# Attention A's front in a four-layer kernel: three projections, selection, the fourth projection, then the first scores; the value tile filled by ScalarE

### What is the reference?

```python
q_geo = _rope(_split_heads(x @ Wq_geo.T, H))      # q_sem, k_sem: the same without _rope
k_geo = _rope(_split_heads(x @ Wk_geo.T, H))
v = _split_heads(x @ Wv.T, H)
q = jnp.concatenate([q_sem, q_geo], axis=-1)
k = jnp.concatenate([k_sem, k_geo], axis=-1)
scores = jnp.einsum('bhqd,bhkd->bhqk', q, k) * scale
scores = jnp.where(causal, scores, jnp.finfo(jnp.float32).min)
attn = jax.nn.softmax(scores, axis=-1)
out = jnp.einsum('bhqk,bhkd->bhqd', attn, v)      # then @ Wo.T, and x = x + ...
```

### Which lines change?

Four things move. (1) The fill of `vg` with zeros goes from GpSimd to ScalarE, and GpSimd's fill with ones stands later, behind its selection tiles. (2) TensorE's order becomes: projections 0, 1, 2, selection, projection 3, then scores with the value products between them. (3) VectorE rotates all four groups in one run before the first row maximum; only the last low part stands behind it. ScalarE's copies follow that order. (4) The raw output weights `woa` are loaded into `att` instead of `U`, so the low part of `woa` can be made after the last keys; the wait for it moves from `exps` to `normalise`. Banks are changed to fit: the fourth projection takes 2 and 3, the values 0 and 1.

```diff
-        wqk_raw, wv_raw, woa_raw = U[:, 0:1024], U[:, 1536:2048], U[:, 8704:9216]
+        wqk_raw, wv_raw = U[:, 0:1024], U[:, 1536:2048]
+        woa_raw = att[:, 0:KD, :].rearrange("p k c -> p (k c)")
...
-        V_BANKS, OUT_BANKS = [2, 3], [4, 5]
-        PJ_BANKS = ((2, 3), (4, 5), (2, 3), (0, 1))
+        V_BANKS, OUT_BANKS = [0, 1], [4, 5]
+        PJ_BANKS = ((2, 3), (4, 5), (2, 3), (2, 3))
...
             pool.memset(kpair[:, :, :, :], 0.0).then_inc(kpair_zero, 1)
-            pool.memset(vg[:, :, :, :], 0.0).then_inc(vg_pad, 1)
-            pool.wait_ge(vg_pad, 1)
-            pool.memset(vg[:, :, :, DH:DH + 1], 1.0).then_inc(vg_pad, 1)
             pool.wait_ge(half_set, 3)
...
+            pool.wait_ge(vg_pad, 1)
+            pool.memset(vg[:, :, :, DH:DH + 1], 1.0).then_inc(vg_pad, 1)
             pool.wait_ge(pj_lo, 2)
             pool.wait_ge(wa_hi, 1)
...
             stack_keys(1)
+            stack_keys(2)
+            stack_keys(3)
             pool.wait_ge(wa_hi, 2)
...
-            stack_keys(2)
-            stack_keys(3)
...
+            act.activation(vg[:, :, :, :].rearrange("p t h d -> p (t h d)"), zero[:, :].broadcast_to([P, TB * H * 2 * DH]),
+                           ACT.Copy).then_inc(vg_pad, 1)
             act.wait_ge(wqk_in[0], 16)
...
             parts_high(0)
+            parts_high(1)
             select_out(0)
-            parts_high(1)
+            parts_high(2)
             select_out(1)
-            parts_high(2)
-            sum_weights(0)
+            parts_high(3)
             act.wait_ge(vg_pad, 2)
             values_copied(0)
+            sum_weights(0)
+            values_copied(1)
             max_out(0)
-            parts_high(3)
-            values_copied(1)
...
-            for g in (1, 2):
+            for g in (1, 2, 3):
                 rotate_plain(g)
                 rotate_low(g - 1)
                 rotate_swapped(g)
...
             for n in range(STEPS):
                 row_max(n)
                 if n == 0:
-                    rotate_low(2)
+                    rotate_low(3)
                 if n % PIECE == PIECE - 1:
                     split_max(n // PIECE)
-                if n == 1:
-                    rotate_plain(3)
-                    rotate_swapped(3)
-                    rotate_low(3)
...
                 if g == 3:
-                    pe.wait_ge(sel_out, 6)
+                    pe.wait_ge(pj_t, 6)
...
                 if i == 0:
-                    pe.wait_ge(pj_t, 6)
+                    pe.wait_ge(sel_out, 4)
                     pe.wait_ge(wa_lo, 1)
+                else:
+                    pe.wait_ge(sel_out, 6)
...
-                        pe.wait_ge(v_out, 1)
+                        pe.wait_ge(v_out, 2)
...
             project_parts(0)
             project_parts(1)
+            project_parts(2)
             select()
-            project_parts(2)
+            project_parts(3)
             scores1(0)
+            project_tokens(0)
             scores1(1)
-            project_parts(3)
-            project_tokens(0)
+            project_tokens(1)
             scores1(2)
             transpose_max(0)
             scores1(3)
-            project_tokens(1)
```

More of the change, by code:

```diff
@@ L605, in exps @@
                         elif k == 1:
-                            act.wait_ge(wa_lo, 2)
                             for q in range(1, NG):
@@ L897, in normalise @@
                     dve.wait_ge(att_set, k)
+                else:
+                    dve.wait_ge(wa_lo, 2)
                 dve.reciprocal(rden[:, :, :], ot[:, :, :, DH:DH + 1].rearrange("p t g o -> p t (g o)")).then_inc(den_inv, 1)
```

### Where does the old version spend its time?

How to read it: one execution, slowest core, us unless ns; L and a number is a source line. 1 busy time by engine, 2 the same in 40 slices (tenths; PEclk the granted TensorE clock), 3 DMA queues, 4 the chain that set the end, 5 groups by cost and what they waited for, 6 DMA issues and landing times.

```text
span 291.9 us, 4854 instructions; the slowest of 8 cores (288.9 to 291.9 us)
## 1 busy us (share of the span) xinstructions
PE 256.2 (88%) x1649; PEld 217.1 (74%) x1649; DVE 213.3 (73%) x512; ACT 158.1 (54%) x321; POOL 140.7 (48%) x151
## 2 busy tenths in 40 slices
PE   8797699999877996797997996998969989898895
PEld 6475587666565886696996895997958979797784
DVE  6869679676758998656969589488695894947554
ACT  5544238787631442257767383484753757756242
POOL 9632921001402097818684594583956838171400
PEclk9998979999999997999999896899978999999999
DMA  6918462000030514300005002040030000000001
GB/s 150 280 64 157 68 144 72 1 1 2 0 128 0 156 32 152 113 2 0 0 3 162 0 13 116 0 157 7 2 126 1 3 0 0 2 0 0 2 0 37
DMA packets 7399, 15.72 MB, mean 54 GB/s; under 512 B 1168, under 2 KB 4112, under 8 KB 7376
## 3 DMA queue, kind: packets, MB, share of 16 engines
q1 hardware_dynamic: 7376, 15.42, 19.1%
HBM read 12.80 MB, written 0.26 MB: 45 GB/s over the span
## 4 chain that ended last, share of the span: by engine, by line
PE 50%; DVE 23%; POOL 11%; issue 10%; ACT 4%; DVEq 0%; POOLq 0%; ACTq 0%
PE psum L1572 9%; PE psum L1194 7%; PE psum L1421 5%; PE psum L1285 4%; PE psum L1225 3%; PE psum L1598 3%; PE psum L1324 3%; DVE attn L1018 3%; PE psum L1304 3%; DVE kst L1025 3%; PE psum L1434 2%; POOL ninv L488 2%; POOL kvinv L484 2%; DVE qinv L1040 2%; DVE xn L799 1%
## 5 line engine op out<-in xcount | busy, mean ns | idle before, releaser
L688 ACT ACTIVATE relu<-psum,bias,scale 128x256 f32<-128x256 f32 x64 | 31.8, 568 | 7.1 <-PE psum L1559 5.4
L445 POOL TENSOR_TENSOR w_lo<-w_raw,w_hi 128x512 fp32r<-128x512 f32 (+1 forms) x24 | 29.3, 1233 | 11.9 <-DVE w_hi L958 11.9
L1572 PE MATMUL psum<-attn,vsb 128*128 128x256 f32 x128 | 34.7, 421 | 0.0
L873 DVE CUSTOM_DVE_ANT_0 xn<-psum,maskrow 128x512 f32<-128x512 f32 (+1 forms) x64 | 27.5, 485 | 6.2 <-PE psum L1285 5.9
L1018 DVE TENSOR_TENSOR attn<-relu 128x512 f32<-128x512 f32 x32 | 27.6, 869 | 4.2 <-ACT relu L688 4.1
L1572 PEld LDWEIGHTS psum<-attn,vsb 128*128 128x128 f32 x128 | 26.5, 217 | 3.6
L480 POOL TENSOR_TENSOR kvinv<-kvss,expo 128x8 f32<-128x8 f32 x8 | 13.1, 1636 | 29.4 <-DVE kvss L1065 29.4
L617 ACT ACTIVATE U<-psum 128x512 f32<-128x512 f32 (+1 forms) x48 | 21.8, 533 | 5.9 <-PE psum L1309 5.6
L495 POOL TENSOR_TENSOR g_lo<-gated,g_hi 128x256 fp32r<-128x256 f32 x16 | 12.9, 803 | 19.8 <-ACT g_hi L736 19.4
L1084 DVE TENSOR_TENSOR gated<-psum,gate 128x256 f32<-128x256 f32 x16 | 6.8, 424 | 19.1 <-ACT agg L730 19.1
L1285 PE MATMUL psum<-ks,qs 128*128 128x512 f32 (+1 forms) x64 | 15.4, 357 | 5.3 <-DVE mx L873 5.2
(11 more groups left out here) (220 smaller groups left out, 797.5 us busy)
## 6 DMA issues: line engine op xcount, KB each, us to landing
w_raw<-in_wb SPq DMA_DIRECT2D x8, 896.0 KB, 5.0
ffn_raw<-in_w SPq DMA_DIRECT2D x3, 768.0 KB, 9.5
kpair<-U SPq DMA_DIRECT2D x9, 128.0 KB, 3.6
qs<-U SPq DMA_DIRECT2D x9, 128.0 KB, 3.8
qw_raw<-in_wq SPq DMA_DIRECT2D x4, 256.0 KB, 4.8
xres<-in_x SPq DMA_DIRECT2D x2, 256.0 KB, 3.6
U<-in_wqk SPq DMA_DIRECT2D x2, 256.0 KB, 6.1
U<-in_consts SPq DMA_DIRECT2D x2, 128.0 KB, 5.5
```

The source lines that it names most:

```text
L445: pool.tensor_tensor(w_lo[p % 2][:, at], w_raw[p % 2][:, at], w_hi[p % 2][:, at].bitcast(F32), ALU.subtract).then_inc(w_lo_set, 1)
L688: act.activation(relu[hh][:, j, :], bank[SIM_BANKS[j // 2]][:, (j % 2) * OWN:(j % 2 + 1) * OWN], ACT.Relu, bias=bias[p % 2][:, j, hh:hh + ...
L873: last = dve.tensor_tensor_reduce(masked[:, (3 * n + j) % 2, c:c + w], bank[to][:, c:c + w], maskrow[:, S - w:S], 1.0, -3.0e38, ALU.add, A ...
L1572: last = pe.matmul(bank[AGG_BANKS[hh]][:, 0:OWN], vsb[p % 2][:, j, hh, :], attn[hh][:, j, :], start=(j == 0), stop=(j == TB - 1))
```

### What were the times without the change?

| | before |
|---|---|
| time, median of 3 (lowest to highest) | 293.77 us (293.48 to 296.31) |
| profiled execution: its time / span of its slowest core (7) | 293.89 us / 291.9 us |
| spans of the eight cores | 288.9 to 291.9 us |
| TensorE busy | 256.2 us, 88% of the span |
| VectorE busy | 213.3 us, 73% |
| ScalarE busy | 158.1 us, 54% |
| GpSimd busy | 140.7 us, 48% |
| chain that ended last | TensorE 50%, VectorE 23%, GpSimd 11%, issue 10%, ScalarE 4% |

### Did it help?

The edit saved 1.3% of the run time.

| | before | after |
|---|---|---|
| time, median (lowest to highest) | 293.62 us (293.37 to 296.31, 4 runs) | 290.12 us (289.25 to 290.69, 4 runs) |
| ratio to before | | 0.9874, 95% interval 0.9836 to 0.9913 |
| profiled execution: time / slowest span | 293.89 / 291.9 us (core 7) | 290.69 / 288.5 us (core 1) |
| mean of the eight spans | 290.2 us | 284.9 us |

The slowest core gained less than the average one: 3.4 us against 5.3 us of span in the profiled executions.

The account below looks back on a forecast made before the run. VectorE was taken to carry the path up to 41.3 us, TensorE's pace to bind attention A after it. 1.4 + 4.7 = 6.1 us, less 0.2 given back, put the time 5.9 us below 293.77: 287.9 us, range 285.6 to 291.0.

Parts of the forecast that it names:

- The middle: Before the second scores: four rotations in a row cut VectorE's waiting from 6.4 to some 1.7 us, 4.7 us gained.
- The head: Kernel start: without GpSimd's two value-tile fills the normalisation starts about 1.4 us earlier; the replacement fill on ScalarE costs nothing.
- What was given back: Deduction of 0.2 us for VectorE and GpSimd sharing fills and rotations, and for TensorE at a reduced clock while it waits.
- strongest way to the other side: Second-score stage: TensorE, waiting for row maxima, starts at the low clock; 5.7 us lost would cancel the gain, giving 293.5 us.
- Everything behind moves by the whole amount: Behind 41 us: a chain of computation that should move by the whole amount gained before it.

### Why was the prediction right in direction and too large in size?

**What the measured gain is.** The kernel takes 290.12 us; the forecast was 287.9 us, with a range up to 291.0. The main cause of the 3.5 us is the order of TensorE's and VectorE's work between the first projection and the second scores. With the new order alone, and the value tile filled by GpSimd as before, the kernel took 290.10 us against 293.49; with the fill alone moved to ScalarE it took 293.32 us, ratio 0.9993 (0.9974 to 1.0013). The stretch from the first projection to the second scores shrank from 29.03 to 24.17 us in the mean over the cores. With the fourth projection and rotation put back behind the first two heads' maxima it was 26.89 us, and the time 292.07 us: the fourth group's place is worth 2.0 us. About 1.6 us remain without it (292.07 us is a ratio of 0.9945 to before); by what is left over they belong to the third projection ahead of the selection, since the fill alone gave nothing measurable and the loading of `woa` gave nothing (290.08 us with it undone).

**The middle: right in size, partly by luck.** The prediction took 4.7 us from VectorE's idle time, since four rotations in a row would keep it busy. The stretch gave 4.86 us, and VectorE did fill up: its idle time in it fell from 7.1 to 2.8 us in the mean over the cores. But the sum had no term for what the new order gives back of TensorE's clock, which entered it as a cost alone. Before, the clock was 0.93 and 0.80 of full speed in the two stretches from 15 to 41 us on core 7, and the fourth projection there, behind a wait, took 4.33 us while the clock fell and rose; after, 2.75 us at 1.00. In the mean of the cores the clock was at 0.50 for 6.5 us between the first projection and the second scores before, and for 1.1 us after.

No run separates the two, but the cores of one order differ in clock and show its price. The stretch on single cores, as start:end, length, each engine's busy time, PEclk, DMA share and GB/s: two cores before, one with the fill alone moved, then one with the fourth group put back late and two of the changed kernel:

```profile
12.07:39.48 27.41, 22.40 (x105) 17.94 (x105) 21.24 (x60) 10.33 (x18) 12.40 (x18) 0.94 0.59 125
11.93:41.55 29.62, 24.55 (x104) 19.93 (x105) 21.62 (x60) 10.99 (x19) 12.39 (x18) 0.85 0.59 128
11.41:42.27 30.86, 25.92 (x104) 21.18 (x105) 21.91 (x60) 11.10 (x19) 12.31 (x19) 0.80 0.60 131
...
10.90:36.13 25.23, 21.31 (x104) 16.65 (x105) 21.27 (x60) 11.08 (x19) 11.10 (x18) 1.00 0.69 153
...
11.53:36.82 25.29, 23.30 (x104) 18.13 (x105) 21.61 (x59) 11.10 (x19) 10.25 (x18) 0.93 0.59 138
10.62:34.18 23.56, 21.91 (x105) 17.02 (x105) 21.08 (x58) 11.10 (x19) 10.50 (x18) 1.00 0.68 156
```

With 3.4 us at 0.50 (the first and the fifth line) the old order takes 27.4 us and the new one 25.3. A straight line through the sixteen cores of the old order (before, and with the fill alone moved), of length against time at 0.50, comes to 26.5 us at full clock. One through thirty-two cores of the new order (the changed kernel, and that with the fill on GpSimd, with the weights ahead of the identity and with `woa` as before) comes to 23.5 us. By this estimate about 3 of the 4.86 us are the order at equal clock and about 2 are clock; the 26.5 us lies outside what was measured, since no core of the old order kept 1.00. That 4.7 and 4.86 agree is thus in part luck.

**The head: the step that failed.** The prediction counted 1.4 us from the reciprocal deviations that GpSimd delayed, as time by which everything behind moves. They did come earlier (VectorE's normalisation at 5.97 us in place of 7.92), but the first projection began only 1.26 us earlier in the mean of the profiled execution and 0.40 us on the slowest core, and only 0.55 to 0.7 us earlier in the mean in four other executions with the same start. By the timed runs of the fill alone that was worth 0.3 us on the slowest core, which is no difference the measurement can tell. The wait moved on: VectorE now waits up to 1.3 us for the second half of the projection weights, and on six of eight cores then needs 1.8 to 2.1 us for a copy that took 1.28 us on seven of eight before. GpSimd's subtraction ran beside this copy in fast cases as in slow ones, and no run separates what draws it out. Loading the weights ahead of the identity changed nothing (289.66 us), since the identity then came late. Before, GpSimd's fills released all eight cores at the same moment, 11.92 to 12.07 us, and hid how unequally their transfers land; after, the starts lie 1.4 us apart, and the time is that of the slowest core.

**What was given back: mis-sized.** The prediction gave back 0.2 us for shared fills and a reduced clock. Measured: the stretch from the second scores to the stage that takes a core's own tokens grew from 79.95 to 81.25 us in the mean. TensorE waits for VectorE's row maxima at 29 to 34 us and its granted clock then falls to 0.5 on five of eight cores. With fourteen added matmuls in those waits the clock stayed at 1.00 on all eight and the stretch was 79.90 us. The five cores lost 1.82 us in the mean and the three that kept 1.00 lost 0.42 us, so about 0.9 of the 1.30 us is the clock; small operations of VectorE, drawn out while GpSimd writes the keys, may be part of the rest, which no run shows by itself. This is the mechanism of the prediction's strongest way to the other side; it came, at about 1 us in the mean and not at the 5.7 us named there. The stretch grew by 1.1 us more than the 0.2 us set down; the gain fell short of the forecast by 2.4 us.

**"Everything behind moves by the whole amount": nearly.** Attention B took 0.8 us less in the mean, inside the range in which its cores differ anyway (154.9 to 158.1 us before). The last feed-forward layer took 13.00 us in place of 12.65 on all cores; the fill alone showed both values on different cores, so the new order does not decide it alone, and its cause stays open. On core 0 TensorE waits 0.78 us there, in place of 0.49, for VectorE's last low part.

**The sum.** 1.26 + 4.86 - 1.30 + 0.81 - 0.35 = 5.3 us for the mean core of the profiled executions. The slowest gained 3.4 us. The prediction reckoned on one core, and the metric is the slowest of eight: over the timed runs the mean span fell by 4.6 us (290.1 to 285.6) and the slowest by 3.6 (291.5 to 287.9). The slowest core of the profiled execution, core 1, stood 3.6 us above the mean: 0.8 us from its start, 1.1 in the stretch to the second scores, where its clock was lower (0.93), and 1.7 in attention B, for a cause that stays open. The start is thus the smallest of the three. With the fill left on GpSimd, and equal starts, the spans still lay 3.9 us apart over the runs, against 2.7 before.

The Trainium skill, page "TensorE: Matmul & The Clock Gate", section "What's actually happening", has activity release a clock that is low by default. The trace agrees: from 22 to 52 us the clock is 1.00 on eight of eight cores with the matmuls added, on three of eight without. The Trainium skill, page "SBUF — State Buffer", section "SBUF: two separate sides", has VectorE's operations with two inputs in SBUF and GpSimd's that read SBUF shut each other out for a whole instruction. The trace agrees for the split of the maxima on core 5 of the changed kernel: 0.61 us with GpSimd writing keys from 27.46 to 30.48 us, against 0.17 us at 34.05, when it wrote none:

```profile
27.46 3.02 POOL L414 TENSOR_SCALAR ks<-kpair,kmask,kones 128x512 fp32r<-128x512 f32 x4 [6.58 <-DMA qs<-U]
...
29.15 0.61 DVE L887 TENSOR_TENSOR m<-zero,mx 128x8 fp32r<-128x8 f32 x1
29.79 0.72 DVE L890 SCALAR_TENSOR_TENSOR m<-mx,m 128x8 fp32r<-128x8 f32 x1
30.56 0.66 PE L1339 MATMUL psum<-ident_r,m 128*128 128x128 f32 x4 [1.01 <-DVE m L890]
...
34.05 0.17 DVE L887 TENSOR_TENSOR m<-zero,mx 128x8 fp32r<-128x8 f32 x1
```

### What carries over to other kernels?

Fill the engine that carries the path by reordering the work of the one that feeds it, and look at the granted clock of both stretches, the one that gets fuller and the one that the waits move to: here the matmuls of the first got faster, and those behind the new waits slower. A wait read off a row is worth only what the next wait behind it leaves: a delay that is the same on all cores can hide unequal transfers, so read each core's wait behind it before counting it. Where idle time of one engine is counted as gain, ask how much of it came from another engine's low clock. And where the metric is the slowest of many cores, price a step by its range over the cores, not by one core's row.

### What did the runs show of the hardware?

TensorE's clock fell to 0.5 without a long pause. On core 5 it was busy 4.16 of 6.00 us from 28 to 34 us, and its longest idle time there was 1.01 us; the clock was then 0.50 from 34 to 40 us. Core 4, busy 4.63 of 6.00 us with much the same waits, the longest of them 0.54 us, kept 1.00. In the stretch behind these waits core 5 then took 82.67 us and core 4 80.27 (79.69 and 80.16 in the kernel before): much the same waits can cost one core much and another next to nothing, in the same execution. A microsecond at 0.50 instead of 1.00 lengthened the stretch from the first projection to the second scores, in which TensorE is not always the limit, by 0.3 to 0.45 us (an estimate, from the straight lines through the cores of each order).
